# A quantised feed-forward stage: rounding on ScalarE, grouped maxima, and another split of the PSUM banks

## The chip, the cores and the metric

The kernel runs on one core of a Trainium2 chip. The metric is the device time of one execution in microseconds (us), lower is better.

## What is computed

Four layers run one after the other on x, eight sequences of 512 tokens with 512 features: cross attention, a feed-forward layer with ternary weights, a second cross attention, and the feed-forward layer that this document is about. The last one, cut to what matters:

```python
def act_quant(x):                      # per token
    scale = 127.0 / clip(max(abs(x), axis=-1), 1e-05)
    return clip(round(x * scale), -128, 127) / scale
def weight_quant(w):                   # one scale for the matrix
    scale = 1.0 / clip(mean(abs(w)), 1e-05)
    return clip(round(w * scale), -1, 1) / scale
h = act_quant(layernorm(x)) @ weight_quant(w1).T     # 512 -> 2048
h = silu(depthwise_conv1d(h, conv_w) + conv_b)       # 3 taps along the tokens
x = x + act_quant(h) @ weight_quant(w2).T            # 2048 -> 512
```

## The kernel before

Every engine has its own instruction stream, and semaphores order them. The phases are divided by a meeting of all engines (`meet`). The last two phases are `prepare_ffn1`, which rounds the weights to ternary values, and `ffn1`, the stage that the change rewrites. x stays in SBUF (`x_sb`) all along.

`ffn1` works through the eight sequences b. The hidden features are 16 chunks m of 128 (`MH`); a chunk has its features on the partitions and the 512 tokens along the row. For a chunk, TensorE computes the first product in eight matmuls (L1540), four with the high f16 half of the normed x and four with the low one. ScalarE writes the middle tap with its bias into a buffer `yc` (L1597). The left tap is added by VectorE (L1734, chunks in `by_dve`), or ScalarE scales it into `lb` (L1602) and GpSimd adds it (L1778, chunks in `by_pool`: 3, 4, 5, 6, 8, 12, 13). VectorE adds the right tap (L1706), after which the PSUM bank is free; the first product goes round `FB` = 4 banks. ScalarE then applies Silu into `y` (L1593) and Abs into `ab` (L1607), and VectorE keeps the running maximum over the chunks in `amax` (L1639 for the first, L1642 for the others).

When all 16 chunks of a sequence are there, TensorE turns `amax` (`maxima`, L1513), VectorE reduces it to one maximum per token (L1654) and makes the scales (L1657 to L1663), TensorE spreads them over the partitions (`spread`, L1519), and VectorE stores them as `s_b` (L1669). This opens the second half of sequence b - 1, which runs beside the first half of sequence b: GpSimd multiplies the chunks by `s_b` (`scale_y`, L1770), VectorE rounds them to f16 whole numbers into `hq` (`round_y`, L1676) by adding and subtracting ROUND = 1.5 x 2^23, and TensorE makes the second product (`second`, L1528). It does so in two passes over the 16 chunks: tiles 0 and 1 of 128 tokens among the chunks of the first product (`first_at`), tiles 2 and 3 at the end of the sequence, in two of the four banks. VectorE adds the result to x (`add_to_x`, L1692), and SyncE sends the sequence out (L1801).

Beside this, x of the next sequence is prepared: statistics on VectorE (L370), the inverse root on GpSimd (L390, L392), norm and maximum on VectorE (`prepare_x`, L1470, L1473; `scale_x`, L1485 to L1488), round up on ScalarE (L1575), round down and scale back on VectorE (`dequantise_x`, L1631), a high f16 half on ScalarE (`hi`, L1580), the low half on GpSimd (`lo`, L1762). TensorE turns both (`turn_x`, L1506) through banks 6 and 7 and ScalarE stores the turned halves (`store_x`, L1584).

The order on each engine is written by hand: every engine walks through steps n = 0 to 18, and at a step does what the tables give it: the first product and the taps of chunk n, the right tap of chunk n - 1, Silu by `silu_at`, scaling and rounding by `round_at`, the second product by `first_at`, x of the next sequence at `STATS`, `TILES`, `ROUND_UP`, `DEQ`, `HI` and `LO`. An engine executes its stream strictly in order. TensorE's wait for a free bank is

```python
def ring(eng, s, b, m, size):
    if m >= size:
        eng.wait_ge(s, START + b * MH + m - size + 1)
```

with the counter `conv3` (right taps) and size `FB`. After the last sequence a tail scales and rounds the last chunks (`round_last`, L1686, and L1750) and makes the second product of the last sequence.

Of the kernel before, what the change touches and what calls it, by code (L numbers as in the profile page):

```python
# [15 lines left out]
ALU = mybir.AluOpType  # L16
ACT = mybir.ActivationFunctionType
AX_X = mybir.AxisListType.X
F32 = mybir.dt.float32
# [19 lines left out]
ROUND = 12582912.0  # L39
QMAX = 127.0  # L40
# [75 lines left out]
def program(nc, d, out):  # L116
    ctx = ExitStack()
    with ctx:
# [10 lines left out]
        W_BYTES, WORK_BYTES = 57344, 79104  # L129
# [1175 lines left out]
        def prepare_ffn1():  # L1305
# [14 lines left out]
            got, summed, steps, all_sums, up = (sem(f"prep_ffn1_{n}") for n in  # L1320
                                                ("loaded", "summed", "steps", "all_sums", "rounded_up"))
            early, small = sem("prep_ffn1_early"), sem("prep_ffn1_conv")
# [31 lines left out]
            def scalar(act):  # L1354
# [9 lines left out]
            def gpsimd(pool):  # L1364
                pool.wait_ge(sums_done, 1)
                pool.partition_all_reduce(tot, sums, P, RADD).then_inc(all_sums, 1)
                ahead["x_rstd"](pool)
# [3 lines left out]
            def vector(dve):  # L1371
# [13 lines left out]
                step(dve.memset(roundc, ROUND))  # L1385
                ahead["x_statistics"](dve)
# [9 lines left out]
                for i in range(8):  # L1396
# [3 lines left out]
                    step(dve.tensor_scalar(result(i), result(i), -1.0, None, ALU.max))  # L1400

            parts["sync"].append(sync)
            for e, f in zip(ENGINES[1:4], (gpsimd, scalar, vector)):
                parts[e].append(f)
            ahead["ffn1"] = sync_early
            return dict(w1=w1, w2=w2, cw=cw, cb=cb, dq=dq, roundc=roundc)


        def ffn1(w):
# [3 lines left out]
            s, sw = work(), weights()  # L1413
            sw.at = 4 * KC * HID
            hq = sw.cut([MH, SEQ], F16)
            xh = sw.cut([NT, DM], F16)
# [3 lines left out]
            y = s.cut([MH, SEQ], F32)  # L1420
            xn = s.cut([NT, DM], F32)
            xl = s.cut([NT, DM], F16)
            xT = s.cut([2 * KC, SEQ], F16)
            YC, LB, FB = 6, 2, 4
            yc, lb, ab = s.cut([YC, SEQ], F32), s.cut([LB, SEQ], F32), s.cut([2, SEQ], F32)
            amax, s_b = s.cut([SEQ], F32), s.cut([SEQ], F32)
            (normed, ax_done, scales, sx_done, x_up, xd_done, xh_done, xl_done, fc_done, conv1, left, added, conv2,
             conv3, silu, absd, maxed, misc_done, misc_free, hscale, diag_s_done, scaled, hq_done,
             out_done, out_free) = (counter(f"ffn1_{n}") for n in (
                 "normed", "x_max", "x_scale_steps", "x_scale", "x_rounded_up", "x_dequantised", "x_hi", "x_lo",  # L1430
                 "fc_computed", "conv_mid", "left_scaled", "conv_left_added", "conv_left", "conv_right", "silu",
                 "abs", "maxed", "misc_computed", "misc_evacuated", "h_scale_steps", "diag_s",
# [7 lines left out]
            first_at = [4, 4, 5, 5, 6, 7, 7, 8, 9, 9, 10, 10, 11, 12, 12, 13]  # L1440
            EVAC_FIRST = 13
            second_at = []
            TAIL = MH - len(second_at)
            STEPS = MH + 3

            by_pool = [3, 4, 5, 6, 8, 12, 13]
# [3 lines left out]
            STATS, TILES, ROUND_UP, DEQ, HI, LO = 1, 3, 8, 9, 10, 10  # L1450
# [14 lines left out]
            def prepare_x(dve, seq, t):  # L1465

                if not (isinstance(seq, int) and seq == 0):
                    dve.wait_ge(xl_done, START + seq * NT)
# [30 lines left out]
            def tensor(pe):  # L1499
                def turn_x(seq, t, ahead):  # L1500
                    if t >= 2 or not isinstance(ahead, int) or ahead:
                        pe.wait_ge(misc_free, START + ahead + max(0, t - 1))
                    pe.wait_ge(xl_done, START + seq * NT + t + 1)
                    for half, src in enumerate((xh, xl)):
                        for k in range(KC):
                            last = pe.transpose(bank16(6 + t % 2)[:, half * KC + k, :], src[:, t, k * P:(k + 1) * P], id16[:])  # L1506
                    last.then_inc(misc_done, 1)

                def maxima(b):
                    pe.wait_ge(misc_free, START + misc(b))  # L1510
                    pe.wait_ge(maxed, START + b * MH)
# [10 lines left out]
                def second(b, m, t0):  # L1522
# [387 lines left out]
```

## Time and profile before

| | |
|---|---|
| median of 3 runs | 2595.93 us (2595.13 to 2599.23) |
| profiled execution, span | 2600.6 us |
| TensorE busy, whole span | 2073.2 us (80%) |
| VectorE busy | 1531.9 us (59%) |
| ScalarE busy | 1291.2 us (50%) |
| GpSimd busy | 719.5 us (28%) |
| mean granted TensorE clock | 0.921 |

The profile names the engines PE (TensorE matmul), PEld (its weight loads), DVE (VectorE), ACT (ScalarE), POOL (GpSimd) and SP (SyncE). The last eight or nine of its forty slices are the last stage:

```profile
PE   2589898999885799999998488888887367777776
DVE  6355545554546644444444555555554789999997
ACT  2265436543654533333332355666565666666662
POOL 0043324331430011111100022222222155555563
```

Each digit is the busy share of 65 us in tenths. In a row of a timeline the first number is the start, the second the time to the end of the last instruction of the merged group; x is the number of instructions, and a bracket gives the idle time before and what ended it. Lines are those of the kernel before.

### The profile page before, as it was taken

Reading aid. Unit: us, or ns where it says so; the run is one execution under the profiler, and the core shown is the slowest. Engines: PE = TensorE matmul, PEld = TensorE weight load, DVE = VectorE, ACT = ScalarE, POOL = GpSimd, SP = SyncE. Lnnn points to the kernel's source line nnn. Section 1 sums busy time; section 2 is a strip of 40 time slices with the busy share of each in tenths; the row PEclk is TensorE's granted clock in tenths of the full one; section 3 lists DMA queues with packets and bytes.
Section 4 is the critical chain, followed back from the end, with each engine's and each line's share of the span. In section 5 each row is a group of like instructions: output and inputs, shape, how many; then the busy total and the mean of one; then the engine's idle time right before and its main releaser. Section 6 shows DMA issues by size and latency. Waiting matters only on the chain. (4 is left out here: it accounts for less than half of the span.)

```text
span 2600.6 us, 42678 instructions
## 1 busy us (share of the span) xinstructions
PE 2073.2 (80%) x15880; PEld 1153.1 (44%) x15880; DVE 1531.9 (59%) x2512; ACT 1291.2 (50%) x1746; POOL 719.5 (28%) x651
## 2 busy tenths in 40 slices
PE   2589898999885799999998488888887367777776
PEld 2266556655663344444443255555554123333332
DVE  6355545554546644444444555555554789999997
ACT  2265436543654533333332355666565666666662
POOL 0043324331430011111100022222222155555563
PEclk9999999999996799999999699989898689999997
DMA  7000000000011100000000200000000000000000
GB/s 261 1 2 2 2 2 2 2 2 2 2 66 68 41 1 0 0 0 0 0 0 15 99 2 0 0 0 0 0 0 34 0 1 17 16 16 16 16 16 33
DMA packets 22113, 47.67 MB, mean 18 GB/s; under 512 B 4449, under 2 KB 4450, under 8 KB 20578
## 3 DMA queue, kind: packets, MB, share of 16 engines
q1 hardware_dynamic: 22002, 46.02, 4.8%
q8 instruction: 90, 1.47, 0.2%
q14 instruction: 21, 0.17, 0.0%
HBM read 37.63 MB, written 8.39 MB: 18 GB/s over the span
## 5 line engine op out<-in xcount | busy, mean ns | idle before, releaser
L689 ACT ACTIVATE work_mem<-psum 77x2048 f16<-77x2048 f16 x128 | 238.7, 1865 | 98.3 <-PE psum L586 98.2
L552 PE MATMUL psum<-work_mem,w_mem 128*128 128x512 f16 x1152 | 262.2, 385 | 30.9 <-DVE work_mem L739 16.7
L834 POOL TENSOR_TENSOR work_mem<-work_mem 128x616 f16<-128x616 f32 x128 | 174.1, 1360 | 399.8 <-ACT work_mem L678 399.8
L615 PE MATMUL psum<-w_mem,work_mem 128*128 128x512 f16 x1152 | 274.4, 395 | 1.6 <-DVE work_mem L786 1.5
L1540 PE MATMUL psum<-work_mem,w_mem 128*128 128x512 f16 x1024 | 250.0, 395 | 6.8 <-DVE work_mem L1706 5.7
L1189 PE MATMUL psum<-w_mem,work_mem 128*128 128x512 f16 x1024 | 235.3, 393 | 17.0 <-DVE work_mem L1245 17.0
L1175 PE MATMUL psum<-work_mem,w_mem 128*128 128x512 f16 x1024 | 242.3, 379 | 0.0
L1528 PE MATMUL psum<-w_mem 128*128 128x512 f16 x512 | 139.4, 398 | 111.9 <-DVE w_mem L1676 98.8
L845 POOL TENSOR_TENSOR work_mem<-work_mem 128x512 f16<-128x512 f32 (+1 forms) x128 | 117.8, 920 | 347.6 <-ACT work_mem L696 347.6
L749 DVE SCALAR_TENSOR_TENSOR work_mem<-psum,consts,work_mem 128x512 f16<-128x512 f32 x96 | 67.7, 746 | 240.5 <-ACT work_mem L668 240.5
L1770 POOL TENSOR_TENSOR work_mem<-work_mem 128x512 f32<-128x512 f32 x120 | 165.0, 1401 | 120.2 <-DVE work_mem L1669 120.2
L552 PEld LDWEIGHTS psum<-work_mem,w_mem 128*128 128x128 f16 x1152 | 111.8, 99 | 163.5 <-DVE work_mem L739 18.1
L595 PE MATMUL psum<-work_mem 77*128 77x65 f16 (+1 forms) x3072 | 109.4, 188 | 92.9 <-ACT work_mem L689 92.3
L615 PEld LDWEIGHTS psum<-w_mem,work_mem 128*128 128x128 f16 x1152 | 113.8, 101 | 137.0 <-issue 19.5
L674 ACT ACTIVATE work_mem<-work_mem,consts 128x616 f32<-128x616 f32 x128 | 103.0, 805 | 140.4 <-DVE work_mem L762 139.0
L1189 PEld LDWEIGHTS psum<-w_mem,work_mem 128*128 128x128 f16 x1024 | 102.2, 101 | 144.8 <-issue 19.3
L1540 PEld LDWEIGHTS psum<-work_mem,w_mem 128*128 128x128 f16 x1024 | 103.3, 102 | 137.6 <-issue 19.6
L1268 POOL TENSOR_TENSOR x_sb<-x_sb,work_mem 128x512 f32 (+1 forms) x32 | 40.5, 1266 | 446.4 <-DVE work_mem L1253 446.4
L570 PE MATMUL psum<-work_mem 128*128 128x154 f16 (+1 forms) x1152 | 156.4, 268 | 8.2 <-DVE work_mem L762 6.6
L1253 DVE TENSOR_TENSOR work_mem<-psum,w_mem 128x512 f32<-128x512 f32 x32 | 22.1, 692 | 224.7 <-PE psum L1189 224.7
L1175 PEld LDWEIGHTS psum<-work_mem,w_mem 128*128 128x128 f16 x1024 | 100.3, 98 | 121.0 <-issue 1.0
L759 DVE TENSOR_REDUCE work_mem<-psum 128x8 f32<-128x616 f32 x128 | 101.6, 794 | 86.2 <-PE psum L576 66.5
(239 smaller groups left out, 3955.9 us busy)
## 6 DMA issues: line engine op xcount, KB each, us to landing
x_sb<-in_x SPq DMA_DIRECT2D x8, 1024.0 KB, 14.3
out_x<-x_sb SPq DMA_DIRECT2D x8, 1024.0 KB, 4.3
w_mem<-in_w_fc SPq DMA_DIRECT2D x1, 4096.0 KB, 14.6
work_mem<-in_w_proj SPq DMA_DIRECT2D x1, 4096.0 KB, 13.8
work_mem<-in_w2T SPq DMA_DIRECT2D x4, 1024.0 KB, 10.7
work_mem<-in_L_wkv SPq DMA_DIRECT2D x1, 3072.0 KB, 14.0
w_mem<-in_w1T SPq DMA_DIRECT2D x3, 1024.0 KB, 7.6
work_mem<-in_L_wq SPq DMA_DIRECT2D x1, 2048.0 KB, 7.7
```

Of the source, the lines that this page charges most:

```text
L552: last = pe.matmul(psum[:, bank_of[q_group[p]] + i, :], wq[:, wi, k, j * P:(j + 1) * P], xT[:, xi * KC + k, :], start=(n == 0), stop=(n == ...
L570: last = pe.matmul(psum[:, bk, gi * HPG * NKEY:(gi + 1) * HPG * NKEY], q[:, qi, g, t * P:(t + 1) * P], kbd[:, ki, g, :, :].rearrange("p h ...
L595: last = pe.matmul(psum[:, 4 + h // 4, (h % 4) * OW:(h % 4 + 1) * OW], eT[0:NKEY, ei, h, :], v[0:NKEY, vi, hh, :], start=(n == 0), stop=(n ...
L615: last = pe.matmul(psum[:, 7, :], oT[:, oi, c, :], wo[:, wi, c, :], start=(n == 0), stop=(n == 3 * OC - 1))
L689: act.activation(eT[0:NKEY, :, :, :].rearrange("p a h n -> p (a h) n"), bank16(2, 2)[0:NKEY], ACT.Copy).then_inc(plan.evacuated["g1"], 1)
L834: pool.tensor_tensor(el[:, u % 2], e, eh[:, u % 2], ALU.subtract).then_inc(ssplit, 1)
L845: pool.tensor_tensor(ol[:, o2], o[:, o2], oh[:, o2], ALU.subtract).then_inc(olo, 1)
L1175: pe.matmul(bank, w["fcT"][:, n % KC, m * P:(m + 1) * P], xT[:, n, :], start=(n == 0), stop=False)
L1189: last = pe.matmul(psum[:, 6 + t % 2, :], h[:, i, m, t * P:(t + 1) * P], w["projT"][:, m, :], start=(m == 0 and i == 0), stop=(m == MH - 1 ...
L1528: ins = pe.matmul(psum[:, FB + t % 2, :], hq[:, m, t * P:(t + 1) * P], w["w2"][:, m, :], start=(m == 0), stop=(m == MH - 1))
L1540: last = pe.matmul(psum[:, m % FB, :], w["w1"][:, n % KC, m * P:(m + 1) * P], xT[:, n, :], start=(n == 0), stop=(n == 2 * KC - 1))
L1770: pool.tensor_tensor(y[:, m, :], y[:, m, :], s_b, ALU.mult).then_inc(scaled, 1)
```

## The change

Everything is in the last stage and its preparation.

- Rounding of the chunks moves from VectorE to ScalarE. `round_y` adds one constant, ROUND16 = 1.5 x 2^23 + 0x6600, and writes f32 into `z`. The low 16 bits of that f32, read as f16, are 1536 plus the rounded number. The second product reads its weights from them (`z16`, every second f16), and a matmul with -1536/128 times the column sums of w2 per tile takes the offset out again. The column sums are made once in `prepare_ffn1`: 16 matmuls and a copy on ScalarE behind the rounding of the weights.
- Abs on ScalarE and the running maximum on VectorE go. Five `tensor_reduce` with absolute value over groups of 4, 4, 4, 2 and 2 chunks come; from the second on, each also reads the result of the one before, which lies in a row of `y` between the groups. They are queued where the last Silu of a group is due.
- x of the next sequence stays f32 until TensorE turns it (four f32 turns in place of eight f16 ones). ScalarE stores the high half from PSUM, VectorE the low half (`store_x_lo`). `hi`, `lo` and their steps go.
- Banks: the first product goes round two (`FB` = 2), the second product has four (`OB` = 2 to 5) and makes all four tiles in one pass, at the steps of the former first one. `add_to_x` moves to steps 15 and 16. `yc` has five buffers instead of six.
- Three more left taps go to GpSimd: `by_pool` has ten chunks.

```diff
-        W_BYTES, WORK_BYTES = 57344, 79104
+        W_BYTES, WORK_BYTES = 57344, 87296
...
+                act.wait_ge(col_done, 1)
+                act.activation(colsum, psum[:, 0, :], ACT.Copy).then_inc(col_stored, 1)
+
+            def tensor(pe):
+                pe.wait_ge(rounded, 1)
+                for m in range(MH):
+                    last = pe.matmul(psum[:, 0, :], ones16, w2[:, m, :], start=(m == 0), stop=(m == MH - 1))
+                last.then_inc(col_done, 1)
...
+            GROUPS = [4, 4, 4, 2, 2]
+            ends = [sum(GROUPS[:i + 1]) for i in range(len(GROUPS))]
+            row = [m + sum(1 for e in ends if e <= m) for m in range(MH)]
+            y = s.cut([MH + len(GROUPS) - 1, SEQ], F32)
+            YC, LB, FB, OB = 5, 2, 2, 2
...
-            EVAC_FIRST = 13
+            project_at = [4, 4, 5, 5, 6, 7, 7, 8, 9, 9, 10, 10, 11, 12, 12, 13]
+            EVAC = 15
...
-            by_pool = [3, 4, 5, 6, 8, 12, 13]
+            by_pool = [2, 3, 4, 5, 6, 7, 9, 10, 12, 13]
...
-                    pe.wait_ge(xl_done, START + seq * NT + t + 1)
-                    for half, src in enumerate((xh, xl)):
-                        for k in range(KC):
-                            last = pe.transpose(bank16(6 + t % 2)[:, half * KC + k, :], src[:, t, k * P:(k + 1) * P], id16[:])
+                    pe.wait_ge(xd_done, START + seq * NT + t + 1)
+                    for k in range(KC):
+                        last = pe.transpose(psum[:, 6 + t % 2, k * P:(k + 1) * P], xn[:, t, k * P:(k + 1) * P], id32[:])
...
+                def project(to, m, t):
+                    if m == 0:
+                        pe.matmul(to, w["minus12"], w["colsum"], start=True, stop=False)
+                    ins = pe.matmul(to, z16[:, m, t * P:(t + 1) * P, 0], w["w2"][:, m, :], start=False,
+                                    stop=(m == MH - 1))
...
+                def second(b, m):
+                    if m == 0 and not (isinstance(b, int) and b == 1):
+                        pe.wait_ge(out_free, START + (b - 1) * NT)
                     pe.wait_ge(hq_done, START + (b - 1) * MH + m + 1)
+                    for t in range(NT):
+                        project(psum[:, OB + t, :], m, t)
...
+                def round_y(b, m):
+                    act.wait_ge(scaled, START + (b - 1) * MH + m + 1)
+                    if m == 0 and not (isinstance(b, int) and b == 1):
+                        act.wait_ge(out_done, START + (b - 1) * NT)
+                    act.activation(z[:, m, :], y[:, row[m], :], ACT.Identity, bias=w["round16"]).then_inc(hq_done, 1)
...
-                        for m in now:
-                            act.wait_ge(silu, START + b * MH + m + 1)
-                            ring(act, maxed, b, m, 2)
-                            act.activation(ab[:, m % 2, :], y[:, m, :], ACT.Abs).then_inc(absd, 1)
+                        if part != "first":
+                            for m in range(MH):
+                                if round_at[m] == n:
+                                    round_y(b, m)
...
+                def store_x_lo(seq, t):
+                    dve.wait_ge(x_hi, START + seq * NT + t + 1)
+                    dve.tensor_tensor(xT[:, 1, :, t * P:(t + 1) * P],
+                                      psum[:, 6 + t % 2, :].rearrange("p (k n) -> p k n", k=KC),
+                                      xT[:, 0, :, t * P:(t + 1) * P], ALU.subtract).then_inc(misc_free, 1)
...
+                    first, to = row[m - GROUPS[g] + 1] - (1 if g else 0), amax if m == MH - 1 else y[:, row[m] + 1, :]
+                    dve.tensor_reduce(to, y[:, first:row[m] + 1, :].rearrange("p m n -> p n m"), AX_X, ALU.max,
+                                      apply_absolute_value=True).then_inc(maxed, 1)
...
-                            if n == EVAC_FIRST:
+                            if n == EVAC:
                                 add_to_x(b, 0)
-                            for m in range(MH):
-                                if round_at[m] == n:
-                                    round_y(b, m)
+                            if n == EVAC + 1:
+                                add_to_x(b, 2)
...
+                            if n in (MH, MH + 1):
+                                store_x_lo(b + 1, 2 * (n - MH))
+                                store_x_lo(b + 1, 2 * (n - MH) + 1)
```

## Rows read from the trace of the kernel before

**Rows 1.** Busy by stretch: length, PE, PEld, DVE, ACT, POOL, granted clock, DMA share, GB/s.

```profile
2058.98:2109.07 50.09, 34.53 (x165) 15.70 (x166) 40.23 (x66) 42.31 (x68) 15.28 (x13) 0.86 0.00 1
...
2242.14:2307.87 65.73, 49.62 (x237) 21.74 (x236) 62.93 (x97) 41.38 (x67) 38.22 (x29) 0.95 0.04 16
...
2504.88:2560.49 55.61, 46.02 (x204) 19.65 (x202) 53.74 (x72) 33.11 (x55) 32.89 (x23) 0.97 0.05 20
2560.49:2600.60 40.11, 20.95 (x72) 8.21 (x72) 24.55 (x38) 0.00 (x0) 12.39 (x8) 0.70 0.14 53
```

**Rows 2.** Groups by line in one sequence, 2242.14 to 2307.87 us.

```profile
L1770 POOL TENSOR_TENSOR work_mem<-work_mem 128x512 f32<-128x512 f32 x16 | 21.6, 1374 | 14.8 <-DVE work_mem L1669 14.8
...
L1676 DVE TENSOR_SCALAR w_mem<-work_mem 128x512 f16<-128x512 f32 x16 | 14.9, 960 | 0.0
...
L1597 ACT ACTIVATE work_mem<-psum,cwb 128x512 f32<-128x512 f32 x16 | 12.3, 770 | 6.6 <-PE psum L1540 6.5
L1642 DVE TENSOR_TENSOR work_mem<-work_mem 128x512 f32<-128x512 f32 x15 | 12.2, 814 | 0.9 <-ACT work_mem L1607 0.6
L1706 DVE SCALAR_TENSOR_TENSOR work_mem<-psum,cwb,work_mem 128x511 f32<-128x511 f32 x16 | 11.9, 746 | 0.3
...
L1607 ACT ACTIVATE work_mem<-work_mem 128x512 f32<-128x512 f32 x16 | 9.8, 626 | 10.5 <-DVE work_mem L1639 6.2 <-DVE work_mem L1642 4.3
...
L1602 ACT ACTIVATE work_mem<-psum,cwb 128x511 f32<-128x511 f32 x7 | 4.8, 679 | 0.0
...
L1639 DVE COPY work_mem<-work_mem 128x512 f32<-128x512 f32 x1 | 0.4, 418 | 0.0
```

**Rows 3.** Waits in the same sequence: total us, times, longest.

```profile
PE psum L1528 <- DVE w_mem L1676: 15.0, 10, 3.4
```

**Rows 4.** VectorE's timeline at the start of two sequences.

```profile
2115.11 0.69 DVE L1669 COPY work_mem<-psum 128x512 f32<-128x512 f32 x1 [0.27 <-PE psum L1519]
...
2242.14 0.69 DVE L1654 TENSOR_REDUCE w_mem<-psum 128x4 f32<-128x512 f32 x1 [0.54 <-PE psum L1513]
...
2246.58 0.69 DVE L1669 COPY work_mem<-psum 128x512 f32<-128x512 f32 x1 [0.28 <-PE psum L1519]
```

**Rows 5.** GpSimd's timeline after the scales of that sequence.

```profile
2247.52 4.95 POOL L1770 TENSOR_TENSOR work_mem<-work_mem 128x512 f32<-128x512 f32 x4 [14.80 <-DVE work_mem L1669]
...
2252.89 1.07 POOL L392 TENSOR_TENSOR w_mem<-w_mem,neghalf 128x4 f32<-128x4 f32 x1
```

**Rows 6.** TensorE's timeline at the start of sequences 1 and 4.

```profile
2108.83 5.25 PE L1540 MATMUL psum<-work_mem,w_mem 128*128 128x512 f16 x16
...
2307.17 0.65 PE L1513 MATMUL psum<-id,work_mem 128*128 128x128 f32 x4 [1.15 <-ACT work_mem L1584]
2307.66 3.62 PE L1540 MATMUL psum<-work_mem,w_mem 128*128 128x512 f16 x16
```

**Rows 7.** Reductions of contiguous rows: duration ns min, median, max.

```profile
L1381 DVE TENSOR_REDUCE consts<-w_mem x2: 2276/2281/2286, 2007.7 to 2009.9; 128x1 f32<-128x2048 f32 x2
...
L1473 DVE TENSOR_REDUCE w_mem<-work_mem x32: 685/686/689, 2027.9 to 2468.5; 128x1 f32<-128x512 f32 x32
```

**Rows 8.** ScalarE's timeline: the round up of x in one sequence.

```profile
2279.38 2.93 ACT L1575 ACTIVATE work_mem<-work_mem,consts,w_mem 128x512 f32<-128x512 f32 x4 [4.49 <-DVE w_mem L1487]
```

**Rows 9.** Busy by stretch, columns as in rows 1, start of sequence 1.

```profile
2107.90:2112.00 4.10, 4.07 (x12) 2.02 (x13) 2.23 (x9) 0.00 (x0) 0.00 (x0) 0.50 0.00 0
```

**Rows 10.** Timeline, end of the preparation and x of sequence 0.

```profile
2048.04 0.69 DVE L1400 TENSOR_SCALAR w_mem<-w_mem 128x2048 f16<-128x2048 f16 x1
...
2052.41 4.50 POOL L1762 TENSOR_TENSOR work_mem<-work_mem,w_mem 128x512 f16<-128x512 f32 x4 [25.19 <-ACT w_mem L1580]
```

**Rows 11.** Timeline after the last sequence's maxima.

```profile
2565.71 12.39 POOL L1770 TENSOR_TENSOR work_mem<-work_mem 128x512 f32<-128x512 f32 x8 [15.00 <-DVE work_mem L1669]
...
2587.40 7.08 PE L1528 MATMUL psum<-w_mem 128*128 128x512 f16 x32 [1.29 <-DVE x_sb L1692]
2594.31 1.41 DVE L1692 SCALAR_TENSOR_TENSOR x_sb<-psum,w_mem,x_sb 128x512 f32<-128x512 f32 x2 [6.96 <-PE psum L1528]
```

More of the change, by code:

```diff
@@ L1520, in spread @@
                     last.then_inc(misc_done, 1)
[L1522 to L1531 removed]
+                def project(to, m, t):
[3 more added lines that the diff above has]
+                                    stop=(m == MH - 1))
+                    if m == MH - 1:
+                        ins.then_inc(out_done, 1)
+                def second(b, m):
+                    if m == 0 and not (isinstance(b, int) and b == 1):
+                        pe.wait_ge(out_free, START + (b - 1) * NT)
+                    pe.wait_ge(hq_done, START + (b - 1) * MH + m + 1)
+                    for t in range(NT):
+                        project(psum[:, OB + t, :], m, t)
                 def body(part, b):
@@ L1546, in body @@
                             for c in range(MH):
-                                if first_at[c] == m:
-                                    second(b, c, 0)
-                            for c in range(MH - TAIL):
-                                if second_at[c] == m:
-                                    second(b, c, 2)
+                                if project_at[c] == m:
+                                    second(b, c)
                     for t in range(NT):
@@ L1554, in body @@
                             turn_x(b + 1, t, misc(b) + (0 if part == "first" else 2))
-                        if part != "first":
-                            for c in range(MH - TAIL + t * TAIL // NT, MH - TAIL + (t + 1) * TAIL // NT):
-                                second(b, c, 2)
                 for t in range(NT):
@@ L1566, in tensor @@
                 spread(NSEQ)
-                for t0 in (0, 2):
-                    for m in range(MH):
-                        second(NSEQ, m, t0)
+                for m in range(MH):
+                    second(NSEQ, m)
             def scalar(act):
@@ L1592, in body @@
                                 act.wait_ge(hq_done, START + (b - 1) * MH + m + 1)
-                            act.activation(y[:, m, :], yc[:, m % YC, :], ACT.Silu).then_inc(silu, 1)
+                            act.activation(y[:, row[m], :], yc[:, m % YC, :], ACT.Silu).then_inc(silu, 1)
                         if n < MH:
@@ L1618, in scalar @@
                 round_up(0)
-                for t in range(NT):
-                    hi(0, t)
                 for t in range(NT):
@@ L1626, in scalar @@
                 body("last", NSEQ - 1)
+                for m in range(MH):
+                    round_last(m)
             def vector(dve):
+                def store_x_lo(seq, t):
[3 more added lines that the diff above has]
+                                      xT[:, 0, :, t * P:(t + 1) * P], ALU.subtract).then_inc(misc_free, 1)
                 def dequantise_x(seq, t):
@@ L1735, in body @@
                                                      in1=c, op0=ALU.mult, op1=ALU.add).then_inc(conv2, 1)
-                    if part != "first":
-                        add_to_x(b, 2)
                 for t in range(NT):
                     dequantise_x(0, t)
+                for t in range(NT):
+                    store_x_lo(0, t)
                 body("first", 0)
@@ L1785, in body @@
                                 norm.rstds(pool, b + 1)
-                            if LO <= n < LO + NT:
-                                lo(b + 1, n - LO)
-                for t in range(NT):
-                    lo(0, t)
                 body("first", 0)
```

132 lines of the change are left out of this document (56 added, 76 removed).

## Prediction
> **What bounds the kernel now.** I read the busy time by stretch first [rows 1]. The last stage runs from the first product at 2058.98 us to the end. Its middle sequences take 65.97 us each on average: the reductions that open sequences 1 and 7 start at 2109.07 and 2504.88 us, which are ends of stretches in [rows 1], six sequences apart. In one of them VectorE is busy 62.93 of 65.73 us, ScalarE 41.38, GpSimd 38.22, and TensorE shows 49.62 at a granted clock of 0.95. So VectorE sets the pace. Second, the groups by line [rows 2]: 16 roundings (L1676) take 14.9 us and 15 maxima (L1642) 12.2 us. Third, the waits [rows 3]: the second product waits 15.0 us per sequence for the roundings. So this stage waits for VectorE nearly everywhere, and its other engines have room.
>
> The same rows hide a second bound. GpSimd's 16 scalings follow the storing of the scales [rows 2], and that store comes 4.44 us after the sequence's first reduction [rows 4]. From there GpSimd works through scalings, additions and the inverse root back to back [rows 5]. Counting VectorE's busy time alone would give a large gain; a count in order of the queues does not.
>
> **What VectorE loses and gets.** Gone: 16 roundings and 16 maxima, 14.9 + 12.2 + 0.4 = 27.5 us, and 3 left taps at 0.75 (now by_pool has ten), 2.2 us. Added: four low halves of x from PSUM, about 0.7 each as L1706 [rows 2], 2.8 us; and five grouped maxima over 4, 5, 5, 3 and 3 rows (from the second group on the former maximum is read along), 20 x 512 = 10240 elements. A plain reduction costs (2.28 - 0.69)/1536 = 1.04 ns an element [rows 7], which gives 11 us. But these read with a step of 2 KB from element to element, which no row shows. Bounds: 1.04 ns if a step is free, 2.08 if each element needs a place of its own in the stream. Neither row is nearer, so I take 1.56: 16.5 us. VectorE's work falls from 62.9 to about 52.5 us (56 at most).
> The Trainium skill (Vector Engine (DVE) Microarchitecture Reference, section 5.2, Measured stream behaviour on trn2) states 1.73 ns per column when one source hops every element, against 1.054 contiguous; no run here shows it yet. By that figure the groups would take 18.2 us and the total below would be some 11 us more.
>
> **ScalarE and TensorE.** ScalarE drops 16 Abs (9.8 us) and 4 Copies of x, and gets 16 roundings of the same shape (taken at 0.6) and three more left taps (0.68): about equal. TensorE gets 4 short products more per sequence and f32 turns of x (four took 0.65 us [rows 6]) in place of eight f16 ones; that is covered by its waits. Weights read as every second f16 are 98 ns loads beside 216 ns products; if they double they are still covered.
>
> **One sequence in order of the queues.** Time 0 is the first reduction. Durations are pitches, a little below the busy times.
> (1) Scales stored and GpSimd started: 5.4 us, as now [rows 4, 5]. The four scalings after it took 4.95 us: 1.24 each undisturbed.
> (2) GpSimd does 12 scalings, 6 additions and the inverse root (1.5 us) before it comes to scaling 12: 18 x 1.26 + 1.5 = 24.2, plus about 1.0 of waits for left taps. Now 30.6.
> (3) ScalarE in step 8 waits for scaling 11, rounds, and only then does the four round_up of x (2.9 us [rows 8]), Silu, mid tap and left tap of chunk 9: 0.6 + 2.8 + 0.5 + 0.7 + 0.7 = 5.3. GpSimd idles for chunk 9 behind it. Now 35.9.
> (4) GpSimd: addition 9, scalings 13 and 14, addition 10: 5.1. Now 41.0.
> (5) VectorE: right tap 10, then the group of five rows (2.75 at 1.04 ns), then both taps of 11; only then are the two banks free for product 13 (2.0 to its end), ScalarE's two taps (1.3), GpSimd's addition (1.3). 9.9. Now 50.9. With four banks product 13 did not wait for chunk 11.
> (6) The tail on VectorE: right tap 13, taps 14, group three (2.75), two additions to x, taps 15, two more additions, low halves 0 and 1, a wait of 0.9 for the turns and high halves of tiles 2 and 3 (the added wait x_hi; the last maxima are queued behind it, and TensorE's next maxima behind those), low halves 2 and 3, two groups of three rows (3.6), TensorE's turn of the maxima (0.85): 17.2. Now 68.1.
> (7) TensorE now has nothing but turns for over 10 us. The trace shows what follows: after the idle tail of the first sequence the granted clock was 0.50 (the lower level, 1.2 GHz) and 16 products took 5.25 us instead of 3.62 [rows 6, 9]; the scales came 6.04 us after the reduction instead of 4.44 [rows 4]. That adds 1.6, with slower turns 1.9: 70.0 us.
> At 1.56 ns, groups two to five lie on this path: 16 rows x 512 x 0.52 ns = 4.3 us. A middle sequence becomes 74.3 against 66.0: six times +8.3 is +50.
>
> **The other stretches.** First sequence (no scalings): now 50.1 us [rows 1]; the same reading gives 57, since two banks make each chunk wait for the right tap two before it, plus 4.3: +11. Last sequence: no inverse root and no round_up, 58.3 by the same steps plus 1.6 and 4.3, 64.2 against 55.6 [rows 1]: +8.5. Preparation: 16 products for the column sums behind the last weight (after 2048.73 [rows 10]), on a TensorE that has idled, 16 x 0.43 = 6.9 at the lower clock (3.5 at the upper, 0.22 each by the 16 in 3.62 us of [rows 6]), and a copy and hand-overs about 1: +8 (4.5 at least). First x: the Copies and GpSimd's four differences (4.50 us [rows 10]) go, turns and low halves come: -3. Drain: today 35.2 us from 2560.49 to the last addition's end [rows 1, 11], with a second pass of 32 products alone (7.08). Afterwards ScalarE rounds beside VectorE's and GpSimd's scalings, 8 pairs at about 1.6 us from 5.3, and one pass of 68 products, a few at the lower clock, ends near 26 (two bounds: 18 + 1.7, and all 68 at 0.216 behind the first); four additions 2.9: 28: -7.
> The output DMAs on SyncE start when the four additions are done, a few us earlier in a sequence; they load nothing that matters. Memory sizes cost nothing.
>
> Sum: 50 + 11 + 8.5 + 8 - 3 - 7 = 67.5. The profiled execution spans 2600.6 and would become 2668; the median of the runs is 4.7 below the span, so I forecast 2595.9 + 67.5, **2663 us**.
>
> **Rivals.** (A) The step of 2 KB costs nothing: 8 x 4.3 = 34 us less, 2629. For it: no row shows a penalty. Against: nothing in the trace reads SBUF f32 so. This is still slower, by +33.
> (B) The hop costs double, 2.08 ns: another 34 us, 2697.
> (C) Faster: VectorE remains the bound. If ScalarE reaches left tap 9 before GpSimd is free (steps 2 to 4 then hide), a sequence is VectorE's 52.5 plus the waits of its tail, about 60, and the sum is 6 x (-6) + 3 + 0 + 8 - 3 - 7 = -35: 2561. It decides at 64 us a sequence: the other stretches then cost what six sequences gain. For it: VectorE was the engine everybody waited for, and GpSimd's operations become shorter as VectorE's conflicting ones go: L1676 took 960 ns in the mean [rows 2], L1770 1374 instead of 1240. Against: the order of the queues written out above.
> (D) The clock does not fall in the tails: 8 x 1.9 = 15 less, 2648; inside my range.
>
> **Chances.** Forecast band, 1.3 to 1.8 ns an element, with D in it, 0.50, A 0.25, B 0.09, C 0.14, other 0.02. For 8 in 10 the range leaves out C and the far end of B: 2608 (A with quicker steps) to 2700. About 0.2%, 5 us, is what a measurement can tell from no change. Faster 0.13 (C), same 0.05 (between C and A), slower 0.82.
>
> **What would show it.** In the new profile: VectorE busy under 0.85 of a sequence with idle stretches behind GpSimd's additions 9 and 13; GpSimd idle near step 9 waiting for ScalarE's left tap; the grouped reductions near 3.3 us for 2048 and 4.1 for 2560 elements (2.2 and 2.8 if the hop is free); the granted clock at 0.5 at each sequence's start; about 8 us more ahead of the first product. I am wrong if a middle sequence takes under 64 us, or if VectorE is still busy all through.

## The result, and the profile after

The changed kernel takes 2693.61 us (median of 4 runs, 2683.22 to 2698.48), the kernel before 2595.53 beside it (4 runs, 2591.76 to 2599.23): ratio 1.037 [1.034, 1.039], slower by 98 us. The forecast was 2663, slower by 67, with a range from 2608 to 2700. The profiled execution spans 2696.5 us.

The page of the changed kernel: its span and the busy tenths in 40 slices. The last stage is the last nine or ten slices.

```profile
span 2696.5 us, 41963 instructions
...
PE   2589899888984999999993888888854666677675
...
DVE  6355544555347444444434555555446667767666
...
PEclk9999999999985999999996999898976878887788
```

No engine is full there any more, and the granted clock stays at 0.7 to 0.8 in most of the stage. The same by stretch (columns as in [rows 1]) for the first sequence, a middle one, the last and the drain (what follows the last sequence's reduction), then two short stretches, at the head of a sequence and in its middle:

```profile
2058.74:2127.62 68.88, 40.83 (x149) 16.80 (x150) 45.00 (x56) 32.78 (x51) 13.83 (x12) 0.82 0.00 0
2284.05:2362.57 78.52, 54.48 (x225) 24.59 (x224) 54.59 (x70) 41.66 (x66) 33.89 (x28) 0.83 0.04 13
2598.10:2665.26 67.16, 49.19 (x208) 21.10 (x206) 37.98 (x42) 36.79 (x58) 32.28 (x26) 0.88 0.04 16
2665.26:2696.50 31.24, 19.62 (x76) 8.98 (x76) 18.11 (x22) 10.79 (x16) 13.56 (x8) 0.77 0.09 34
2282.90:2287.70 4.80, 4.80 (x14) 2.26 (x15) 2.22 (x9) 0.14 (x1) 0.00 (x0) 0.50 0.00 0
2320.00:2324.00 4.00, 3.75 (x9) 1.34 (x10) 2.39 (x5) 2.28 (x5) 0.00 (x0) 0.50 0.00 0
```

VectorE lost 8 us of work in a middle sequence (54.6 busy, 62.9 before), and the sequence became 78.5 us long. Over the six of them (2127.62 to 2598.10) it is 78.41 on average against 65.97. So VectorE idles for 24 us of each.

The groups of that middle sequence that the change touches (line, engine, names and shapes, count; busy us, mean ns; idle before):

```profile
L1780 POOL TENSOR_TENSOR work_mem<-work_mem,ctxT 128x512 f32<-128x512 f32 x16 | 20.5, 1309 | 27.5 <-DVE ctxT L1705 27.5
...
L1605 ACT ACTIVATE work_mem<-work_mem,ctxT 128x512 f32<-128x512 f32 x16 | 11.2, 718 | 2.3 <-POOL work_mem L1780 2.3
...
L1677 DVE TENSOR_REDUCE work_mem<-work_mem 128x512 f32<-128x2560 f32 x2 | 9.2, 4601 | 0.0
...
L1677 DVE TENSOR_REDUCE work_mem<-work_mem 128x512 f32<-128x2048 f32 x1 | 3.8, 3776 | 0.0
...
L1677 DVE TENSOR_REDUCE w_mem<-work_mem 128x512 f32<-128x1536 f32 x1 | 1.9, 1914 | 0.0
L1677 DVE TENSOR_REDUCE work_mem<-work_mem 128x512 f32<-128x1536 f32 x1 | 1.9, 1902 | 0.0
```

The five grouped maxima take 16.8 us, the forecast had 16.5. The waits of the same sequence (us in total, times, longest):

```profile
ACT w_mem L1627 <- PE psum L1565: 28.2, 12, 9.2
POOL work_mem L1780 <- DVE ctxT L1705: 27.5, 1, 27.5
POOL w_mem L1788 <- ACT work_mem L1632: 16.9, 6, 6.0
DVE w_mem L1725 <- POOL w_mem L1788: 14.9, 7, 4.2
...
PE psum L1565 <- DVE w_mem L1725: 10.8, 5, 4.0
...
PE psum L1525 <- DVE w_mem L1658: 8.0, 1, 8.0
...
PE psum L1532 <- DVE w_mem L1677: 5.2, 1, 5.2
```

Four of these lines are one ring: ScalarE's taps wait for the first product, GpSimd's addition for ScalarE, VectorE's right tap for GpSimd, and the first product for the right tap that frees its bank. The second product's wait of 15.0 us for roundings [rows 3] has gone. The timeline shows the ring turning in the next sequence, which begins at 2362.57 (start, duration, engine; in brackets the idle time before and its releaser):

```profile
2374.21 5.06 PE L1565 MATMUL psum<-w_mem 128*128 128x512 f16 x16 [3.38 <-DVE w_mem L1725]
...
2391.09 3.79 DVE L1677 TENSOR_REDUCE work_mem<-work_mem 128x512 f32<-128x2048 f32 x1
...
2396.50 1.31 DVE L1508 TENSOR_SCALAR w_mem<-w_mem 128x4 f32<-128x4 f32 x1
...
2397.22 2.91 ACT L1593 ACTIVATE work_mem<-work_mem,consts,w_mem 128x512 f32<-128x512 f32 x4
2397.93 0.75 DVE L1725 SCALAR_TENSOR_TENSOR w_mem<-psum,cwb,w_mem 128x511 f32<-128x511 f32 x1
...
2398.74 3.60 PE L1565 MATMUL psum<-w_mem 128*128 128x512 f16 x8 [3.93 <-DVE w_mem L1725]
...
2402.37 0.78 ACT L1627 ACTIVATE w_mem<-psum,cwb 128x512 f32<-128x512 f32 x1 [1.72 <-PE psum L1565]
...
2403.80 1.27 POOL L1788 TENSOR_TENSOR w_mem<-w_mem,work_mem 128x511 f32<-128x511 f32 x1 [6.02 <-ACT work_mem L1632]
...
2405.11 0.75 DVE L1725 SCALAR_TENSOR_TENSOR w_mem<-psum,cwb,w_mem 128x511 f32<-128x511 f32 x1 [4.20 <-POOL w_mem L1788]
```

Right tap 7 stands on VectorE behind the first grouped maximum (3.79) and the scale of x (to 2397.8). TensorE, with two banks, can't start product 9 before it. After 3.93 us of waiting that product takes 3.60 us; at the upper clock eight such matmuls take 1.89. Only then come ScalarE's taps, GpSimd's addition 9, and VectorE's right tap, each after a wait. The first row shows the same earlier in the sequence: TensorE waits 3.38 us for a bank at product 3, and the 16 matmuls behind it take 5.06 us.

### The profile page after: what moved, and what is told of

It reads as the page before. It is cut to its first block and busy times, and to the rows that moved or that the text cites. A ratio compares the mean times of both kernels' runs of the same rounds, so it can differ in the third digit from the quotient of the medians.

```text
span 2696.5 us, 41963 instructions
## 1 busy us (share of the span) xinstructions
PE 2114.5 (78%) x15800; PEld 1174.5 (44%) x15800; DVE 1467.8 (54%) x2305; ACT 1294.6 (48%) x1739; POOL 687.7 (26%) x646
## 5 line engine op out<-in xcount | busy, mean ns | idle before, releaser
L1565 PE MATMUL psum<-w_mem 128*128 128x512 f16 x1024 | 282.3, 429 | 89.3 <-DVE w_mem L1725 87.8
L554 PE MATMUL psum<-work_mem,w_mem 128*128 128x512 f16 x1152 | 262.7, 386 | 30.9 <-DVE work_mem L741 16.7
L1177 PE MATMUL psum<-work_mem,w_mem 128*128 128x512 f16 x1024 | 242.2, 379 | 0.0
L1565 PEld LDWEIGHTS psum<-w_mem 128*128 128x128 f16 x1024 | 106.7, 108 | 249.3 <-DVE w_mem L1725 111.1
L1780 POOL TENSOR_TENSOR work_mem<-work_mem,ctxT 128x512 f32<-128x512 f32 x120 | 156.4, 1324 | 210.7 <-DVE ctxT L1705 210.7
L1627 ACT ACTIVATE w_mem<-psum,cwb 128x512 f32<-128x512 f32 x128 | 99.2, 775 | 217.7 <-PE psum L1565 217.6
L554 PEld LDWEIGHTS psum<-work_mem,w_mem 128*128 128x128 f16 x1152 | 111.7, 99 | 163.9 <-DVE work_mem L741 18.1
L1725 DVE SCALAR_TENSOR_TENSOR w_mem<-psum,cwb,w_mem 128x511 f32<-128x511 f32 x128 | 94.7, 749 | 132.0 <-POOL w_mem L1788 129.6
L1177 PEld LDWEIGHTS psum<-work_mem,w_mem 128*128 128x128 f16 x1024 | 100.3, 98 | 120.9 <-issue 0.8
L588 PE MATMUL psum<-id,work_mem 128*77 128x128 f16 x2048 | 150.9, 232 | 0.0
```

What stands on the lines that cost most here:

```text
L554: last = pe.matmul(psum[:, bank_of[q_group[p]] + i, :], wq[:, wi, k, j * P:(j + 1) * P], xT[:, xi * KC + k, :], start=(n == 0), stop=(n == ...
L588: last = pe.transpose(bank16(2 + i)[0:NKEY, h, :], src[:, u % 2, h, :], id16[:])
L1177: pe.matmul(bank, w["fcT"][:, n % KC, m * P:(m + 1) * P], xT[:, n, :], start=(n == 0), stop=False)
L1565: last = pe.matmul(psum[:, m % FB, :], w["w1"][:, n % KC, m * P:(m + 1) * P], xT[:, n // KC, n % KC, :], start=(n == 0), stop=(n == 2 * KC ...
L1780: pool.tensor_tensor(y[:, row[m], :], y[:, row[m], :], s_b, ALU.mult).then_inc(scaled, 1)
```

## The experiments

Differences in us below are differences of ratios times 2595.5. The changed kernel is at 1.0366, +95 by this count (the 98 above is the difference of the medians). Busy times given as means over the middle sequences are over the second to the sixth of the six.

**1. Two banks alone, in the kernel before.**

```diff
-            YC, LB, FB = 6, 2, 4
+            YC, LB, FB = 6, 2, 2
```
(in the kernel before, the first product in two banks; everything else, the two passes of the second product too, as it was)

> The kernel before with one edit: the first product goes round two banks instead of four; all else as before. Theory: the two banks alone cost most of the loss: with VectorE's queue of 63 us a sequence and a product that may only start two right taps later, 4 to 8 us are added to each of eight sequences, 30 to 60 us more, 2625 to 2655. Rival, the loss is in what the change adds to VectorE and ScalarE (hops, a longer chain through ScalarE) and the banks are hidden: under 10 us more.

Measured: 2642.27 us, 1.0155 [1.0128, 1.0181], +40. A middle sequence by stretch, and two of its waits:

```profile
2334.57:2406.82 72.25, 52.78 (x238) 22.34 (x237) 61.61 (x97) 41.72 (x67) 37.94 (x29) 0.91 0.04 15
```
```profile
PE psum L1540 <- DVE work_mem L1706: 18.8, 12, 3.1
...
POOL work_mem L1778 <- ACT work_mem L1602: 16.1, 5, 8.0
```
The time is inside the range expected. With nothing else changed the same ring appears: product behind right tap (18.8 us), addition behind left tap (16.1). Two banks are enough to make the kernel slower. VectorE is still busy 61.6 of 72.3, with the old work.

**2. Four banks back in the changed kernel.**

```diff
-            YC, LB, FB, OB = 5, 2, 2, 2
+            YC, LB, FB, OB = 5, 2, 4, 4
...
-                    for t in range(NT):
-                        project(psum[:, OB + t, :], m, t)
+                    for t in (t0, t0 + 1):
+                        project(psum[:, OB + t % 2, :], m, t)
```
(with the second pass at each sequence's end and the additions to x at step 13 and at the end, as in the kernel before)

> The changed kernel with the banks of before: the first product goes round four banks, the second one has two and makes two passes, the additions to x stand at step 13 and at the end. Theory: TensorE's and with it everybody's wait for the right tap two chunks back is what keeps VectorE idle (24 of 78.5 us); without it a sequence falls to VectorE's 54.6 us plus waits at its ends, 60 to 64 us, and the tail is filled with the second pass, so the clock stays up: 110 us less or more, 2560 to 2590. Rival, the chain ScalarE, GpSimd, VectorE through left taps 9 and 13 sets the pace whatever the banks: less than 30 us less, 2665 or more.

Measured: 2628.74, 1.0103 [1.0071, 1.0134]: −68, between the two ranges and far above the 2560 to 2590 expected. The banks with their two passes (no run takes these apart in the changed kernel) are the largest single part, but they don't hold all of it. The kernel is still slower than before, and VectorE, which was to become the bound, is busy 56.1 of 68.9 us in the mean of the middle sequences.

**3. Running maxima on top.** The changed kernel with four banks, and ScalarE's Abs with VectorE's pairwise maximum again:

```diff
-            GROUPS = [4, 4, 4, 2, 2]
+            GROUPS = [1] * MH
...
+                            act.activation(ab[:, m % 2, :], y[:, m, :], ACT.Abs).then_inc(absd, 1)
...
-                    dve.tensor_reduce(to, y[:, first:row[m] + 1, :].rearrange("p m n -> p n m"), AX_X, ALU.max,
-                                      apply_absolute_value=True).then_inc(maxed, 1)
+                        dve.tensor_tensor(amax, amax, ab[:, m % 2, :], ALU.max).then_inc(maxed, 1)
```

> The changed kernel with the banks and two passes of before (as in the run with four banks) and also Abs on ScalarE and the running maximum on VectorE instead of the grouped reductions. Theory: with four banks VectorE is near its bound again, so the 16.8 us of hopping reductions against some 12 us of running maxima count, and ScalarE has room for 16 Abs (8 us): 3 to 5 us a sequence less than with four banks alone (2629), 2590 to 2605. Rival, ScalarE (50 us with Abs) delays left taps and Silu, and nothing is gained: 2625 to 2645.

Measured: 2592.58, 0.9979 [0.9966, 0.9993]: −32 against experiment 2, inside the range expected. The reason expected is not what the trace shows: VectorE's busy time falls only from 56.1 to 54.7 us in the mean of the middle sequences, 11 us over eight, because its running maxima are slow too.

**4. Running maxima, two banks.** The same edit in the changed kernel itself:

> The changed kernel with its two banks, but the maxima run along in pairs again (ScalarE's absolute value of each chunk, then one maximum on VectorE at about 0.8 us). Theory (VectorE's order decides: a group of five rows takes 4.6 us while the next product waits for a bank; small maxima let the right taps through): the gain seen with four banks, 36 us, comes here too, 2650 to 2670. Rival (with two banks ScalarE's 9.8 us of absolute values a sequence stand in the chain product, mid tap, right tap): no gain or slower, 2690 to 2720.

Measured: 2640.91, 1.0170 [1.0147, 1.0194]: −51, more than with four banks, and lower than expected. The 9.8 us of Abs per sequence cost nothing that shows. Of the middle sequences' busy time VectorE loses only 1.2 us in the mean (54.5 to 53.3), while the sequence loses 6.9 (78.5 to 71.6). So the groups cost little by their work. That leaves their length in one piece ahead of a right tap: with two banks a product waits for that tap, as the timeline above shows for the first group.

**5. The hop.** The grouped maxima read neighbouring addresses; same sizes and places. (It takes other maxima than the reference asks for.)

```diff
-                    dve.tensor_reduce(to, y[:, first:row[m] + 1, :].rearrange("p m n -> p n m"), AX_X, ALU.max,
+                    flat = y[:, first:row[m] + 1, :].rearrange("p m n -> p (m n)")
+                    dve.tensor_reduce(to, flat.rearrange("p (n m) -> p n m", n=SEQ), AX_X, ALU.max,
```

> The changed kernel with one edit: the grouped reductions read the same number of elements from neighbouring addresses instead of hopping 2 KB from element to element. The maxima are then taken over other values, so the scales and the output differ; the amount of work and the waits are the same. Theory: the hop costs VectorE 16.8 - 11.1 = 5.7 us a sequence, of which the two groups of five rows and the two of three (4.6 to 2.75 and 1.91 to 1.66 us each, 4.2 together) lie on the path: eight times 4.2 is 34 us less, about 2660. Rival 1, VectorE's busy time is the bound: all 5.7 count, 46 us less. Rival 2, the banks and the queues set the pace and the reductions hide beside them: under 10 us less.

Measured: 2644.69, 1.0177 [1.0155, 1.0199], −49. Its groups:

```profile
L1678 DVE TENSOR_REDUCE work_mem<-work_mem 128x512 f32<-128x2560 f32 x2 | 5.6, 2810 | 0.0
L1678 DVE TENSOR_REDUCE work_mem<-work_mem 128x512 f32<-128x2048 f32 x1 | 2.3, 2277 | 0.0
L1678 DVE TENSOR_REDUCE w_mem<-work_mem 128x512 f32<-128x1536 f32 x1 | 1.8, 1752 | 0.0
L1678 DVE TENSOR_REDUCE work_mem<-work_mem 128x512 f32<-128x1536 f32 x1 | 1.7, 1741 | 0.0
```
The maxima fall from 16.8 to 11.4 us, 5.4 x 8 = 43 us of work, and the time falls by 49. So the hop is paid in full, though VectorE idles for nearly a third of the time. The number is nearer to the rival's 46 than to my 34, yet the idle time speaks against VectorE's work as the bound, and experiment 7 rules it out. The timeline above has the better reading: the first group, which the forecast held to be covered, is on the path too. Its hop is 1.5 us, which makes 4.2 + 1.5 = 5.7 us a sequence, 46 in all. The last 3 us lie within the interval.

**6. Groups of three rows.**

```diff
-            GROUPS = [4, 4, 4, 2, 2]
+            GROUPS = [3, 2, 2, 2, 2, 2, 3]
```

> The changed kernel with groups of 3, 2, 2, 2, 2, 2 and 3 chunks: six grouped maxima read three rows each (1536 elements, 2 KB apart) and the last reads four; 22 rows instead of 20. If the price of the step depends on the number of rows (1.90 us at three, 3.78 at four, 4.60 at five): six of 1.90 and one of 3.78, 15.2 us a sequence instead of 16.8, and no group of 4.6 us ahead of a right tap: 2665 to 2685. If three rows were cheap only because these groups stand at the sequence's end: the five in the middle take about 2.8 each, 20 us a sequence, and the time is 2700 to 2720.

Measured: 2645.76, 1.0188 [1.0168, 1.0208], −46, further down than expected. The reductions of one middle sequence:

```profile
L1677 DVE TENSOR_REDUCE work_mem<-work_mem 128x512 f32<-128x1536 f32 x6 | 11.4, 1908 | 0.0
...
L1677 DVE TENSOR_REDUCE w_mem<-work_mem 128x512 f32<-128x2048 f32 x1 | 3.6, 3604 | 0.0
```
Three rows cost 1.91 us wherever they stand in the sequence; four cost 3.6. The price goes by the number of rows. The work falls only 1.8 us a sequence (15.0 against 16.8), 14 in all, yet 46 us come back. The rest fits the shorter piece ahead of each right tap, 1.9 instead of 3.8 to 4.6, as in experiment 4; no run here keeps the work and changes only the length of the pieces.

**7. Three additions back from GpSimd.**

```diff
-            by_pool = [2, 3, 4, 5, 6, 7, 9, 10, 12, 13]
+            by_pool = [3, 4, 5, 6, 8, 12, 13]
```

> The changed kernel with the seven left taps on GpSimd of before instead of ten; VectorE adds the other three. Theory: GpSimd's queue and the two taps of ScalarE lie on the path up to chunk 10; 3 additions (1.25 each), 3 left taps (0.6) and the hand-overs leave it and 2.2 us come to VectorE, which idles there: 3 to 5 us a sequence less, 2655 to 2670. Rival, VectorE's busy time counts: 2.2 us a sequence more, 2712.

Measured: 2672.38, 1.0287 [1.0261, 1.0314], −21, just above the range expected. The ring's longest way leads over GpSimd, and work given to VectorE shortens it: VectorE is busy 1.0 us more per middle sequence (55.5 against 54.5), and the sequence is 3.0 us shorter. This is what rules out VectorE's busy time as the bound.

**8. A warm clock.** Matmuls whose result nobody uses, behind the turns:

```diff
+                        if t in (1, 3):
+                            pe.wait_ge(conv3, START + b * MH + MH - 1)
+                            for _ in range(16):
+                                pe.matmul(psum[:, 0, :], w["w1"][:, 0, 0:P], w["w2"][:, 0, :],
+                                          start=True, stop=True)
```

> The changed kernel with 16 matmuls without use behind the turns of tiles 1 and 3 in each sequence (into bank 0, after the right tap of chunk 14), so that TensorE is not idle in the tail of a sequence. Theory: the granted clock at the start of each sequence is 0.5 because TensorE idled 5 to 8 us before; kept busy it stays at 1.0, the scales come 1.6 us sooner and product 2 and 3 too: 2 to 3 us a sequence, 15 to 25 us less in all, 2670 to 2680. Rival, the clock costs nothing since VectorE has other work then: no difference, within 5 us of 2694.

Measured: 2671.12, 1.0278 [1.0250, 1.0306], −23. TensorE's timeline of this kernel at the head of a sequence:

```profile
2413.54 4.26 PE L1580 MATMUL psum<-w_mem 128*128 128x512 f16 x16
2418.93 0.66 PE L1532 MATMUL psum<-id,w_mem 128*128 128x128 f32 x4 [1.13 <-DVE w_mem L1682]
2419.42 3.62 PE L1565 MATMUL psum<-w_mem 128*128 128x512 f16 x16
```
The 16 products take 3.62 us, in the changed kernel 5.89, and the turn of the maxima 0.66 instead of 1.11. The falls further on in the sequence are still there:

```profile
2429.03 5.02 PE L1565 MATMUL psum<-w_mem 128*128 128x512 f16 x16 [3.28 <-DVE w_mem L1730]
...
2453.54 3.60 PE L1565 MATMUL psum<-w_mem 128*128 128x512 f16 x8 [3.95 <-DVE w_mem L1730]
```
So the 23 us are the price of the lower clock at the heads alone, some 3 us a sequence (75.2 us a middle one against 78.4).

**9. ScalarE's rounding up of x later.**

```diff
-            STATS, TILES, ROUND_UP, DEQ = 1, 3, 8, 9
+            STATS, TILES, ROUND_UP, DEQ = 1, 3, 11, 12
```

> The changed kernel with the round up of x moved on ScalarE from step 8 to step 11 (and the step back on VectorE from 9 and 10 to 12 and 13). Theory: at step 8 the four activations (2.9 us) stand between scaling 11 and left tap 9, for which GpSimd idles 6.0 us; at step 11 ScalarE waits for TensorE anyway. 2 to 4 us a sequence less, 2665 to 2680. Rival, tap 9 waits for TensorE's product at the lower clock anyway (the tap started 1.7 us after ScalarE was free): under 1 us a sequence, 2686 to 2694.

Measured: 2697.77, 1.0377 [1.0352, 1.0402], no change. ScalarE and TensorE in this kernel where the block of 2.91 us stood:

```profile
2397.06 0.61 ACT L1623 ACTIVATE work_mem<-w_mem 128x512 f32<-128x512 f32 x1
2398.58 3.59 PE L1565 MATMUL psum<-w_mem 128*128 128x512 f16 x8 [3.94 <-DVE w_mem L1725]
...
2402.21 0.78 ACT L1627 ACTIVATE w_mem<-psum,cwb 128x512 f32<-128x512 f32 x1 [4.54 <-PE psum L1565]
```
The time of the block has become a wait for the product, as the rival said. This is the step of the forecast that falls.

**10. The rounding alone in the kernel before.** Four banks, two passes, running maxima, f16 turns, seven additions on GpSimd; only the rounding goes to ScalarE, read as f16 halves, with its column sums (and the buffers that it needs, YC = 5).

```diff
-                    dve.tensor_scalar(hq[:, m, :], y[:, m, :], ROUND, ROUND, ALU.add, ALU.subtract).then_inc(hq_done, 1)
...
+                    act.activation(z[:, m, :], y[:, m, :], ACT.Identity, bias=w["round16"]).then_inc(hq_done, 1)
```

> The kernel before with one part of the change: rounding on ScalarE read as f16 halves with the column sums; running maxima, f16 turns of x, four banks and two passes, seven left taps on GpSimd stay as before (five buffers yc). Theory: VectorE's 62.9 us a sequence fall by the 14.9 of the roundings to 48, ScalarE's 41.4 rise to about 51; a sequence takes 56 to 61 us in place of 66, the preparation 6 to 8 more, the drain 5 less: 2525 to 2570. Rival, the chain scaling, rounding on ScalarE in its strict order, left tap, addition costs as much as VectorE gains: 2590 to 2610.

Measured: 2567.34, **0.9881 [0.9857, 0.9905]**: faster than both kernels. A middle sequence by stretch:

```profile
2232.75:2294.09 61.34, 49.75 (x242) 21.61 (x240) 54.62 (x80) 50.83 (x83) 37.72 (x29) 0.97 0.05 17
```
VectorE is as busy as in the changed kernel, 54.6 us, but in 61.3 us instead of 78.5, at a clock of 0.97. It lost 8.3 us, not the 14.9 of the roundings, so the 48 us expected was wrong: the running maxima take 945 ns here and 814 before, and the four operations that scale x back 964 instead of 476. No run shows why.

Some of the gain lies ahead of the stage. The profiled executions span 2564.4 and 2600.6 us, 36.2 apart. ScalarE's first rounding of the weights, in the last preparation, starts at 2013.57 here and at 2021.51 before, so 7.9 of the 36.2 come from the stages ahead and 28 from this one and its preparation. In the twelve profiled executions of kernels with the new preparation (the changed kernel among them) this rounding starts between 2009.84 and 2017.58, in the two with the old one at 2020.70 and 2021.51. These kernels also differ in the memory layout and in one argument that the description of the change leaves out, `dynamic_dma_scratch_size=1024`; no run tells whether one of them does it, or chance.

**11. The changed kernel with four banks, running maxima and seven additions.** What is left of the change is the rounding and the f32 turns.

> Four banks, two passes, running maxima, and seven of the additions on GpSimd instead of ten; against the faster of both kernels what is left of the change is the rounding on ScalarE and the f32 turns of x with low halves on VectorE. Theory (GpSimd's chain of scalings and additions still sets part of the pace, each addition fewer is worth what it was with two banks, 21 us for three): 2570 to 2585, and the rest up to the kernel with the rounding alone (2567) is the price of the f32 turns. Rival (with four banks VectorE is the bound and three left taps of 0.75 us come onto it, 8 x 2.2 = 18 us): 2593 to 2612.

Measured: 2567.23, 0.9881 [0.9858, 0.9905]: −25 against experiment 3 by the additions, a little under the range expected, and the same as experiment 10. The f32 turns with the low halves on VectorE bring nothing and cost nothing that shows.

**12. Experiment 10 with x a step later** (the rounding up at step 9, what follows it one step later too).

> The kernel before with the rounding alone on ScalarE (the one of 2567 us), and in it the four rounding-up operations of x one step later, at step 9, with the dequantising, the halves and GpSimd's differences behind it. ScalarE waits 3.0 us less for GpSimd in a sequence if the block stood ahead of a left tap that GpSimd wants: 2550 to 2563. Rival: the turns of x come later in the tail and TensorE waits: 2567 to 2590.

Measured: 2571.10, 0.9900 [0.9881, 0.9919], in the rival's range: no better than experiment 10, and the intervals overlap.

The parts in one row, from the changed kernel down: four banks and two passes −68, running maxima −32, three additions off GpSimd −25, f16 turns 0; and from there to the kernel before, the rounding back to VectorE, +31. The order matters (the maxima are worth 51 while there are two banks).

## Why the prediction was right, and where not

The sign and the mechanism held: a queue-order bound through GpSimd, ScalarE, VectorE and two banks, with VectorE idle (busy 0.70 of a sequence). The rival that counted VectorE's busy time (C, 2561) fails here for the reason written beside it. Its 2561 is close to what the rounding alone gives (2567), but that kernel keeps four banks.

The size was less good. 2694 is inside the range, but near its end and 31 us above the forecast. It is nearest to rival B (2697), whose price isn't the one measured: B had 2.08 ns an element, the groups cost 1.64. By the forecast's own count that price adds only 16 x 512 x 0.08 ns, 5 us in eight sequences. The other 26 us are in the steps and stretches below. By the steps, with the sequence that begins at 2362.57:

(1) GpSimd starts 7.53 us after the reduction; the forecast had 5.4 + 1.9 by the clock. Right.
(2) Scaling 11 ends at 34.0, 26.5 us later; forecast 25.2. GpSimd waits 2.6 for left taps, not 1.0; 1.6 of it is for tap 3, behind product 3 at the lower clock.
(3) **Failed.** Addition 9 starts 7.3 us later, the forecast had 5.3 "behind round_up". By experiment 9 the block costs nothing. The path is right tap 7 behind the first group of rows, product 9 behind that for want of a bank, and that product at the lower clock. The forecast left the first group off the path ("groups two to five"), and it let the clock fall only at the heads. Of the missing 2.0 us, 1.7 are the fall of the clock at this product (3.60 − 1.89). That the forecast came within 2.0 us here is luck: ScalarE happens to be through with its block and a Silu at 2400.6, 1.7 us before the product that it then waits for. A sum near the mark doesn't confirm its steps.
(4) Additions and scalings: 5.8, forecast 5.1.
(5) From addition 10 to addition 13: 11.5; forecast 9.9 and 1.3 for the hop of its group. Right.
(6) The tail 19.9; forecast 17.2 and 3.0. The sum is right, not its parts: the two groups of three rows at 1.90 each are close to the price without a hop (1.74 to 1.75 in experiment 5), so the hop is paid in the first three groups.
(7) The clock: 0.50 at the head of a sequence, as forecast; experiment 8 gets 23 back for the heads, which rival D put at 15. It fell at products 3 and 9 too, behind waits of 3.38 and 3.93 us for a bank. The trace of the kernel before already had such a fall in the middle of a sequence (granted clock 0.50 from 2343.30 to 2346.80), and the forecast passed over it:

```profile
2341.36 1.03 PE L1528 MATMUL psum<-w_mem 128*128 128x512 f16 x2 [3.38 <-DVE w_mem L1676]
...
2343.59 3.62 PE L1540 MATMUL psum<-work_mem,w_mem 128*128 128x512 f16 x8
```

Together 78.4 against 74.3: six sequences +75, forecast +50. In proportion the first sequence is the worst-sized term: +18.8, forecast +11. Two banks alone make it 60.1 us (experiment 1, 2058.2 to 2118.3), +10 instead of the +7 taken, and with running maxima the changed kernel has 60.7 there (experiment 4, 2051.0 to 2111.7), so the groups in place of them cost 8.2, not the 4.3 of the hop only. Their whole length ahead of right taps would explain it. Last sequence +11.6 (8.5). Drain: the last addition ends 26.4 us after the last reduction instead of 35.2, −8.8 (−7); the forecast's "near 26" for the end of the products doesn't follow from the bounds beside it, 19.7 and about 21, and they ended at 24.3. Preparation and first x +4.7 together (+5); the 16 products for the column sums took 6.2 (6.9), mostly at the lower clock. These come to 101 us, and the two spans differ by 95.9: in these two executions the changed kernel entered the last preparation 4.9 us sooner (2016.61 against 2021.51, see experiment 10), which the forecast had at nothing.

The hop: I took 1.56 ns an element between 1.04 and 2.08, and the mean is 134.1 us / (8 x 10240) = 1.64. It is 1.84 (3.78 us for 2048) and 1.80 (4.60 for 2560), but 1.24 for three rows; the forecast's signs, 3.3 and 4.1 us, were too low for the long groups. The Trainium skill (Vector Engine (DVE) Microarchitecture Reference, section 5.2, Measured stream behaviour on trn2) has 1.73 ns per column where one source hops 4 KiB at every element; the groups of four and five rows bear it out roughly, those of three don't. VectorE's work became 54.6 us, where 52.5 was taken; the "56 at most" beside it is a slip, since 2.08 ns an element makes 57 to 58.

GpSimd's operations became shorter as said: 1309 ns a scaling, 1374 before. ScalarE's rounding takes 718 ns, where 0.6 us was taken; ScalarE has room for it (busy 41.7 of 78.5 us).

## What to carry to other kernels

Before work is moved off the busiest engine, find the ring that hands a buffer from engine to engine, and ask what the change does to its depth and to the longest single operation in it: here VectorE got 8 us less to do in a sequence and the time of the kernel rose by 98, because two banks, long reductions and more additions on GpSimd lengthened the ring. Do such a change part by part; one of its parts alone was 1.2% faster, and the others cost 126 us. Cut long operations so that the one that frees a buffer doesn't stand behind them. And look through the trace of before for each place where the clock falls, not only for the one that comes to mind.

## What was not expected of the hardware

- A grouped maximum on VectorE over rows 2 KB apart: 1.90 us for three rows of 512, 3.60 to 3.80 for four and 4.50 to 4.65 for five. From neighbouring addresses the same sizes took 1.75, 2.28 and 2.81. So three rows cost 9% over contiguous, and four and five 58 to 67%. Why the price jumps there was not tried.
- The granted clock of TensorE fell to 0.50 in the middle of a sequence too, behind waits of 3.4 and 3.9 us for a bank; the eight matmuls of product 9 took 3.60 us instead of 1.89.
- Some of VectorE's operations changed their time from kernel to kernel with the same shapes: a running maximum 814 ns before and 945 in experiment 10, the scaling back of x 476 before, 816 in the changed kernel, 964 in experiment 10. What sets it is open.
- ScalarE's Identity with a bias per partition took 718 ns in the changed kernel, Abs of the same shape 623 in experiment 10.
